# One-node rows of four slots in attention, and two side tasks moved to other stages of a graph and expert kernel

**Trace summary.** How to read it: one execution, slowest core, us unless ns; L and a number is a source line. 1 busy time by engine, 2 the same in 40 slices (tenths; PEclk the granted TensorE clock), 3 DMA queues, 4 the chain that set the end, 5 groups by cost and what they waited for, 6 DMA issues and landing times. The chain is left out here.

```text
span 1817.7 us, 25365 instructions
## 1 busy us (share of the span) xinstructions
PE 1510.8 (83%) x6860; PEld 920.2 (51%) x6861; DVE 1121.1 (62%) x2293; ACT 613.3 (34%) x1855; POOL 841.5 (46%) x1048
## 2 busy tenths in 40 slices
PE   3577756699993999999994857999999999679998
PEld 2466544344551444444443644666666666345554
DVE  7895334389961111211124857898888899379895
ACT  2376765301110000000001115666666667311110
POOL 2377667611103777672003337777777776000000
PEclk9788888899995999999997988999999999689999
DMA  8000000222205866666203212221222233200001
GB/s 323 1 1 1 1 1 1 75 81 74 55 25 210 297 211 211 210 216 223 92 23 122 72 47 59 59 57 55 55 55 58 58 54 40 113 6 12 35 23 44
DMA packets 61126, 152.41 MB, mean 84 GB/s; under 512 B 15737, under 2 KB 26992, under 8 KB 60918
## 3 DMA queue, kind: packets, MB, share of 16 engines
q1 hardware_dynamic: 28950, 91.81, 14.0%
q0 software_dynamic: 17664, 37.51, 9.0%
q10 hardware_dynamic: 14432, 22.16, 3.7%
HBM read 116.83 MB, written 34.43 MB: 83 GB/s over the span
## 5 line engine op out<-in xcount | busy, mean ns | idle before, releaser
L1126 PE MATMUL hidden_ps<-ixing_and_expert_weights,token_turned 128*128 x544 | 238.5, 597 | 0.4 <-issue 0.3
L1455 POOL DMA_INDIRECT left_of_edge<-left_rows,gather_index x200 | 192.3, 962 | 86.6 <-issue 47.1
L1084 POOL DMA_INDIRECT edge_rows<-edge_row,address x160 | 188.5, 1178 | 80.5 <-issue 67.9
L431 POOL TENSOR_TENSOR mix<-mix,ixing_and_expert_weights 128x256 f32 x224 | 162.6, 726 | 77.9 <-POOL mix L431 50.5
L694 PE MATMUL slot_product<-ixing_and_expert_weights 128*128 128x256 f32 x448 | 138.2, 456 | 72.5 <-ACT ixing_and_expert_weights L621 69.7
L1558 ACT ACTIVATE edge_value<-left_of_edge,edge_value 128x64 f32<-128x64 f32 x800 | 195.8, 336 | 0.1
L1200 DVE TENSOR_TENSOR expert_hidden<-hidden_ps,expert_bias 128x512 f32<-128x512 f32 x17 | 11.8, 692 | 260.0 <-PE hidden_ps L1126 260.0
L1126 PEld LDWEIGHTS hidden_ps<-ixing_and_expert_weights,token_turned 128*128 128x128 f32 x544 | 102.9, 192 | 124.2 <-issue 124.2
L694 PEld LDWEIGHTS slot_product<-ixing_and_expert_weights 128*128 128x128 f32 x448 | 95.5, 226 | 109.4 <-ACT ixing_and_expert_weights L613 56.4
L881 PE MATMUL node_product<-mix,ixing_and_expert_weights 128*128 128x512 f32 x320 | 143.8, 605 | 6.0 <-PEq L99 6.0
L1490 DVE TENSOR_REDUCE slot_best<-score_spread_ps 128x4 f32<-128x512 f32 x200 | 137.0, 686 | 4.9 <-PE score_spread_ps L1615 4.6
(11 more groups left out here) (321 smaller groups left out, 2712.8 us busy)
## 6 DMA issues: line engine op xcount, KB each, us to landing
ixing_and_expert_weights<-in_L_ffn_w SPq DMA_DIRECT2D x8, 4096.0 KB, 16.4
expert_weight<-in_L_ffn_w SPq DMA_DIRECT2D x8, 2048.0 KB
token_rows<-mix SPq DMA_DIRECT2D x17, 512.0 KB, 15.0
slot_token<-token_rows ACTq DMA_DIRECT2D x17, 512.0 KB, 3.7
expert_rows<-expert_result ACTq DMA_DIRECT2D x17, 512.0 KB, 6.0
expert_bias<-in_L_ffn_b SPq DMA_DIRECT2D x16, 512.0 KB, 17.6
x_nodes<-in_x SPq DMA_DIRECT2D x9, 512.0 KB
out<-x_nodes SPq DMA_DIRECT2D x9, 512.0 KB
```

Of the source, the lines that this page charges most:

```text
L431: nc.gpsimd.tensor_tensor(mine, mine, sums[:, g // 2 % 2, g % 2:g % 2 + 1, :], ALU.add).then_inc(added, 1)
L1084: pool.indirect_dma_start(out=edge_rows, out_offset=bass.IndirectOffsetOnAxis(ap=raw.address[:, j:j + 1], axis=0), in_=raw.row[:, j, :], i ...
L1126: ins = pe.matmul(hidden_ps[:, j, cols], token_turned[:, j, k, :], weight1[:, buffer, k, cols], start=(k == 0), stop=(k == KT - 1))
L1455: pool.indirect_dma_start(out=left[:, j, k, :], out_offset=None, in_=left_rows, in_offset=bass.IndirectOffsetOnAxis(ap=index[:, j, k:k + 1 ...
```

**Timings so far.**

| quantity | before |
|---|---|
| median of three runs | 1822.85 us (1818.89 to 1823.91) |
| the profiled execution's own time | 1819.79 us |
| its span in the trace | 1817.7 us |
| PE busy | 1510.8 us (83%) |
| DVE busy | 1121.1 us (62%) |
| POOL busy | 841.5 us (46%) |
| ACT busy | 613.3 us (34%) |
| mean granted clock of PE | 0.923 of full speed |

**Reference program.**

```python
x = x + gnn(layernorm(x), edge_weight, bias)      # a 1024 x 1024 mixing matrix built from the edges
x = x + experts(layernorm(x))                     # top-1 of 8, each 1024 -> 2 x 512 -> 1024
x = x + attention(layernorm(x), edges)
x = x + fp4_feed_forward(layernorm(x))            # 1024 -> 352 -> 1024, blockwise quantised

# attention: every node also has an edge to itself
x = rmsnorm(x) * rms_w @ W_down                   # 1024 -> 256
xl, xr = (x @ Wl).reshape(n, 4, 64), (x @ Wr).reshape(n, 4, 64)
msg = xl[src] + xr[dst]
act = where(msg > 0, msg, 0.2 * msg)
e = einsum('ehd,hd->eh', act, att)
m = segment_max(e, dst)
p = exp(e - m[dst])
alpha = p / (segment_sum(p, dst)[dst] + 1e-16)
out = segment_sum(alpha[..., None] * xl[src], dst) @ W_up
```

**Patch.** A row of attention now belongs to one node: the edges of a node, its own included, fill consecutive rows of four slots, 128 rows to a group and 49 groups. The right side of a row comes by one-hot matmuls from two neighbouring tiles, the four slots share it, and the maximum is taken within the row. ACT multiplies the values of three slots and DVE those of the first. A new stage, merge_rows, finds each node's maximum by scans along the rows, fades each row's sum and adds the rows to their nodes. The linear part of the score is computed once for each node, in the projections. The place of an edge is its node's first slot plus its rank among the edges of the node. This rank comes from counts by block of 125 edges, made during mixing, plus comparisons within the block, made on DVE beside the first five expert tiles. The quantising of the last weights moves from mixing to the later expert tiles. The loops of attention and experts, rolled before, are written out.

```diff
+            def count_block(b):
+                pe.wait_ge(lo_hots, b + 1)
+                after(pe, counts_taken, b)
+                for k in range(RB):
+                    ins = pe.matmul(rank_ps[:, k * HIS:(k + 1) * HIS], lo_hot[:, b % HOTS, k, :], hi_hot[:, b * RB + k, :],
+                                    start=True, stop=True)
+                ins.then_inc(counted, 1)
+
+            def sum_rows():
+                pe.wait_ge(rows_ready, 1)
+                pe.matmul(rows_ps[:, 0:HIS], c.before[:], rows_f[:], start=True, stop=True)
+                pe.matmul(rows_ps[:, HIS:2 * HIS], c.ones[:], rows_f[:], start=True, stop=True).then_inc(rows_summed, 1)
+
+            def find_block(b):
+                pe.wait_ge(lo_turns, b + 1)
+                if b == 0:
+                    pe.wait_ge(places_ready, 1)
+                after(pe, picks, 2 * b - 1)
+                for k in range(RB):
+                    ins = pe.matmul(rank_ps[0:RP, k * 2 * HIS:(k + 1) * 2 * HIS], lo_turned[:, b % 2, k * RP:(k + 1) * RP],
+                                    place[:, :, :, b * RB + k], start=True, stop=True)
+                ins.then_inc(found_ready, 1)
...
+            def place_nodes():
...
+            def turn(b):
+                dve.wait_ge(row_here[b % 2], 16 * (b // 2 + 1))
+                after(dve, found_ready, b - 1)
+                nc.vector.tensor_scalar(lo_turned[:, b % 2, :], lo_row[:, b % 2, :], c.part[:, 0:1], None, ALU.is_equal
+                                        ).then_inc(lo_turns, 1)
+
+            def pick(b):
+                mine = slice(b * RB, (b + 1) * RB)
+                dve.wait_ge(found_ready, b + 1)
+                nc.vector.tensor_tensor(picked[:, b % 2, :, :, :],
+                                        rank_ps[0:RP, 0:RB * 2 * HIS].rearrange("p (k v h) -> p k v h", k=RB, v=2),
+                                        spread(hi_hot[:, mine, :], 2, 2), ALU.mult).then_inc(picks, 1)
+                dve.wait_ge(picks, 2 * b + 1)
+                nc.vector.tensor_reduce(found[:, b % 2, :, :], picked[:, b % 2, :, :, :], AX.X, ALU.add).then_inc(picks, 1)
+                dve.wait_ge(picks, 2 * b + 2)
+                nc.vector.scalar_tensor_tensor(raw.base[:, mine], found[:, b % 2, :, 0], 256.0, found[:, b % 2, :, 1], ALU.mult, ALU.add)
 
...
+    COMPARED = RBLOCKS // 2
+    pieces_of = {g: range(2 * (g - COMPARED), min(2 * (g - COMPARED) + 2, len(pieces))) for g in range(COMPARED, XS)}
...
+            for b in range(RBLOCKS):
+
+                after(pool, compared, b - 1)
+                pool.dma_start(node_row[:, b % 2, :], node_rows[b * RB * RP:(b + 1) * RB * RP].partition_broadcast(RP)
+                               ).then_inc(node_row_here[b % 2], 16)
+            pool.wait_ge(addressed, 1)
+            for k in range(RK):
+                pool.indirect_dma_start(out=table, out_offset=bass.IndirectOffsetOnAxis(ap=address[0:RP, k:k + 1], axis=0),
+                                        in_=raw.entry[:, k, :], in_offset=None).then_inc(table_filled, 16)
+            for h in range(HIS):
+                rows = P if h < HIS - 1 else LAST
+                pool.indirect_dma_start(out=table, out_offset=bass.IndirectOffsetOnAxis(ap=address[0:rows, RK + h:RK + h + 1], axis=0),
+                                        in_=self_entry[0:rows, h, :], in_offset=None).then_inc(table_filled, 16)
...
+            def turn_piece(q):
+
+                kind, w, b, half = pieces[q]
+                rows = piece_rows(q)
+                pe.wait_ge(quantiser.done, q + 1)
+                after(pe, weights_taken, q)
+                for k in range(HB if kind == "wide" else FB):
+                    cols = P if kind == "wide" else min(P, FF - k * P)
+                    ins = pe.transpose(hidden_turned_ps[0:cols, k, 0:rows], level[0:rows, q % 2, k * P:k * P + cols], c.ident[0:rows, 0:rows])
+                ins.then_inc(weights_turned, 1)
...
+            def compare_block(b):
+
+                rank = Link(dve, rank_step)
+                rank.count = 2 * b + 2
+                mine = slice(b * RB, (b + 1) * RB)
+                dve.wait_ge(node_row_here[b % 2], 16 * (b // 2 + 1))
+                after(dve, compared, b)
+                rank(nc.vector.tensor_tensor(same, node_row[:, b % 2, :].rearrange("p (k e) -> p k e", k=RB),
+                                             spread(raw.node[:, mine], 2, RP), ALU.is_equal))
+                rank(nc.vector.tensor_tensor(same, same, spread(earlier, 1, RB), ALU.mult))
+                nc.vector.tensor_reduce(position[0:RP, mine], same, AX.X, ALU.add).then_inc(compared, 1)
+
...
+            for g in range(-1, XS):
+                if g >= 0:
+                    take_hidden(g, g % 2, g // 2)
+                    for b in (2 * g, 2 * g + 1):
+                        if b < RBLOCKS:
+                            compare_block(b)
+                    if g == COMPARED:
+                        address_edges()
+                    for q in pieces_of.get(g, ()):
+                        quantise(q)
+                if g + 1 < XS:
+                    find_expert("first")(g + 1, (g + 1) % 2, (g + 1) // 2)
+                    add_bias(g + 1, (g + 1) % 2, (g + 1) // 2)
+                    multiply(g + 1, (g + 1) % 2, (g + 1) // 2)
+                if g >= 0:
+                    find_expert("second")(g, g % 2, g // 2)
+                    take_result(g, g % 2, g // 2)
...
+            def take(t, j):
                 dve.wait_ge(sided, t + 1)
-                nc.vector.tensor_scalar(both[:, bass.ds(t, 1), :], sides_ps[:, j:j + 1, :], 1.0, None, ALU.mult).then_inc(sides_taken, 1)
-
...
+                nc.vector.tensor_tensor(linear[:, j, :, :], both[:, t, :, 0:HD], spread(low_att[:], 1, 2), ALU.mult).then_inc(linears, 1)
+                dve.wait_ge(linears, 2 * t + 1)
+                nc.vector.tensor_reduce(both[:, t, :, HD:HE], linear[:, j, :, :].rearrange("p s (h d) -> p s h d", h=NH), AX.X, ALU.add
+                                        ).then_inc(linears, 1)
+                dve.wait_ge(linears, 2 * t + 2)
...
+            def match_rows():
+
+                dve.wait_ge(broadcast, 16)
+                for side in range(2):
+                    nc.vector.tensor_scalar(row.hot[:, side, :], row_lanes, float(side * P), c.part[:, 0:1], ALU.subtract, ALU.is_equal)
...
+    ZB, VB, OWN = 4, 2, 1
...
+            for g in range(NG):
+
+                after(pool, values, g - ZB + 1)
+                after(pool, scaled, g - ZB + 1)
...
+                    pool.indirect_dma_start(out=left[:, g % ZB, k, :], out_offset=None, in_=left_rows,
+                                            in_offset=bass.IndirectOffsetOnAxis(ap=c.table[:, g, k, 0:1], axis=0)
+                                            ).then_inc(here[g % ZB], 16)
...
+            def make_values(g):
+                act.wait_ge(scored, g + 1)
+
+                after(act, sums, g - VB + 1)
+                nc.scalar.activation(value[:, g % VB, :, :, HW], score[:, g % VB, :, :], ACT.Exp).then_inc(exps, 1)
+                act.wait_ge(exps, g + 1)
+                for k in range(OWN, SLOTS):
+                    for h in range(NH):
+                        ins = nc.scalar.mul(value[:, g % VB, k, h, 0:HW], left[:, g % ZB, k, h * HW:(h + 1) * HW],
+                                            value[:, g % VB, k, h, HW:HW1])
+                ins.then_inc(scaled, 1)
+
+            def take_sums(g):
+                act.wait_ge(sums, g + 1)
+                nc.scalar.copy(row.sums[:, g, :], sum_ps[:, g % 2, 0:NH * HW1]).then_inc(taken, 1)
+
+            for g in range(NG + 1):
...
+            def score_edges(g):
+                link = Link(dve, step)
+                link.count = g * STEPS
+                dve.wait_ge(here[g % ZB], (g // ZB + 1) * SLOTS * 16)
+                dve.wait_ge(rights, g + 1)
+                nc.vector.tensor_tensor(message[:], left[:, g % ZB, :, :], spread(right_ps[:, g % 2, 0:HE], 1, SLOTS), ALU.add
+                                        ).then_inc(added, 1)
+                dve.wait_ge(added, g + 1)
+
+                after(dve, exps, g - VB + 1)
+                now = score[:, g % VB, :, :]
+                link(nc.vector.tensor_copy(now, message[:, :, HD:HE]))
+                link(nc.vector.scalar_tensor_tensor(message[:, :, 0:HD], message[:, :, 0:HD], 0.0,
+                                                    spread(high_att[:, 0:HD], 1, SLOTS), ALU.max, ALU.mult))
+                link(nc.vector.tensor_reduce(part[:], message[:, :, 0:HD].rearrange("p k (h d) -> p k h d", h=NH), AX.X, ALU.add))
+                link(nc.vector.tensor_tensor(now, now, part[:], ALU.add))
+                link(nc.vector.tensor_reduce(row.best[:, g, :], now.rearrange("p k h -> p h k"), AX.X, ALU.max))
+                nc.vector.tensor_tensor(now, now, spread(row.best[:, g, :], 1, SLOTS), ALU.subtract).then_inc(scored, 1)
+
+            def make_values(g):
+                dve.wait_ge(exps, g + 1)
```

(141 more changed lines are left out.)

915 lines of the change are left out of this document (519 added, 396 removed).

**After the run.** The edit cost 0.67% of the run time.

The kernel became slower, by 0.7%: 1833.62 us (median of 8, 1826.86 to 1837.07) against 1818.99 us (median of 8, 1815.57 to 1823.91), a ratio of 1.0067 with a 95% interval of 1.0047 to 1.0088. The range of the prediction, 1665 to 1772 us, missed it by 62 us. Times here are medians of a kernel's runs, and one run, 1866.89 us with the pieces' turns moved behind the second products, lay 1.9% above the fastest of its kernel, so it is left out of that median, and of its trace only what waits for what is read.

What follows compares the result with a forecast made beforehand. Attention was taken as bound by DVE at 5.2 us a row, the experts by POOL's late scatters, mixing by PE. Attention -140, scatters +30, projection +10, mixing -7 took 1820 to 1713 us; predicted 1715, range 1665 to 1772.

Steps and rivals of the forecast that it cites:

- Attention: Attention stage: 365 us instead of 505, -140, from the work on rows, filling and the new merge.
- The sum by rows: Attention: 49 rows of work at 5.2 us each with gaps, three DVE passes among them, plus 15 us filling: 270 us.
- The merge: End of attention: some 25 us of scans and turns, then 49 additions of about 1.4 us apiece: 95 us.
- The way to end slower: Attention: PE's lower clock or queued gathers make a row 7.5 us; with merge 140, experts another 25: 1895 us; slower 0.05.
- Mixing: Mixing stage: DVE's quantising is exchanged for counting, and PE nearly fills the stage anyway: -7 us.
- The experts: Expert stage: POOL's scatters start later, near 718 us, and the reload ends near 996 us: +30 us.
- POOL's scatters: Experts: begin only when ranks are compared, near 718 us; 170 of them end near 990, the reload near 996: +30.
- PE's turns of the quantised pieces: Experts: PE's turns of the quantised weights hide behind the scatters and reload; no time of their own was added.
- The projections: Projection stage: row one-hots are gained on DVE, +10 us.

**Why the prediction was wrong.**

**Main cause.** Two side tasks were put into the in-order streams of PE and DVE at places where each waits for the other or for memory. Moving the ranks' work behind half a tile of products, with no work removed, took the kernel from 1833.6 to 1764.7 us; loading the raw weight pieces a tile earlier took it to 1796.7 us; both together to 1727.3 us; and with the second piece's turn moved too, 1701.9 us. These 132 us are of order and buffers, not of work, and they hide what attention won: the 17.6 us by which the trace grew are 174 us of loss in mixing and in the experts against 157 us of gain in attention, and 0.6 us of the other stages. What is left of the quantising after all of these edits is 15 us (with two of them and the quantising left out, 1687.3 us).

**Attention: right.** Forecast were 365 us in the place of 505; it took 348.2. The sum by rows held almost to the term: 49 rows of work from 1255.4 us to 1507.3 are 5.14 us each, where 5.2 was said, with three passes of 1220 to 1232 ns on DVE. The merge took 81 us from its first instruction, where 95 was said. The way to end slower that the prediction named, PE at its lower clock in the thinner loop, came half: the granted clock fell to 0.80, from 0.93, yet DVE stayed the fuller engine (290 us busy of 348, PE 233), and a row still took 5.14 us.

**Mixing: the step that failed first.** The prediction said that mixing exchanges DVE's quantising for counting while PE nearly fills it anyway, for -7 us; it measured +81.3. It compared busy times (PE near full, DVE relieved), and as busy times both held: PE had been busy for 183 of 204 us, and DVE's busy time fell from 166 to 126 us. What it left out is that a new pair of dependences ran PE to DVE and back in one tile. DVE stood up to 17.5 us a tile at the router's scores that PE makes at the end of its next tile, and PE stood 5.5 to 7.5 us ahead of its products for the pick behind that. Of the 81 us, 45.5 are added idle time of PE and 22.3 are slower products (166.1 us for the same 320, from 143.8; with the shift they take 144.9), and the rest is the finds and counts, less the quantised turns that went. The shift by one place gave 74.7 us of the stage back; at 210.6 us it is then 6.6 us longer than before the change, and that is what the exchange put at -7 us costs with nearly all of the alternation gone (PE still waits 5.8 us for the picks).

**The experts: right about the scatters, wrong about what would end the stage.** The prediction let the stage end with POOL's scatters, +30 us, and PE's turns of the quantised pieces hide behind them; it measured +92.3, and POOL was idle for the last 62 of them. The scatters themselves came as said: they began 161 us after the tokens were placed, where 162 was said, and the reload behind them was issued 440 us after that, where the forecast had it done by then. Had they ended the stage, 5 us behind that issue, it would have lost 35 us in the place of 30. Without the quantising they do end it, and somewhat earlier, at +16. The mistake was to price the pieces by PE's turns alone. Three things came with them. The raw pieces were loaded just ahead of use into buffers that had only then come free, beside 6 MB of expert weights, and DVE waited 108 us for them: 38 us of the stage, as the earlier loads show. The second piece shared a PSUM bank with the hidden turn, so PE waited for ACT at the start of each tile and then ran its first products in 15.7 us instead of 13.9 in most of these tiles: 24 us, as the moved turn shows. The remaining 16 us, down to the run without pieces, are nearly all in the scatters: with the moved turn the tiles end the stage only 2 us behind them; and the reload is issued 435.4 us after the tokens were placed, against 421.3 without the pieces (a scatter takes 1216 ns against 1178, and the issue between the 160 of them 66.5 us against 58.3). That is 38, 24, 16 and the floor of 16: 94, for the 92.3 that were measured.

**The projections** were put at +10 us for the one-hots and took +2.5, a size that changed nothing.

Rivals. That the ranks' work itself lengthens mixing is refuted: it is all there in the kernel of 1764.7 us. That PE's place for the first turn of a piece holds the experts back is not borne out: with the turns behind the second products and the loads still late, the kernel took 1841.1 us. But a wait for ACT's store came into the chain there, so a small share of the place is not excluded; with the loads early and the turn where it was, PE's waits ahead of these turns fell from 23.6 to 2.8 us. That the lower clock is a cause of its own is not borne out either: it came and went with the waits. What in the pieces (their transfers, DVE's work, ACT's issues) makes the scatters slower was not taken apart.

**What to carry to other kernels.**

Before a side task is woven into engines that run in order, draw for one tile which engine's instruction waits for which, through the neighbouring tiles too: a chain that went PE, DVE, PE within a tile made a stage of 204 us 81 us longer here, although both engines looked idle for a good part of it, and one place of shift, with products between the two, took nearly all of that away. A side load is priced by its time to landing beside the transfers of its stage, and is issued a whole tile ahead; four buffers used in place gave that in the memory of two and two. A side task also takes a bank and a staging buffer from the main chain: let its last use lie as far as possible from the main chain's next.

**What the runs showed of the hardware.**

A wait of PE costs more than its length. The granted clock in the kernel after, in the wait at the head of one mixing tile, in the first half of the products and in the second:

```profile
521.90:529.40 7.50, 0.04 (x2) 0.04 (x1) 6.44 (x9) 0.71 (x2) 2.85 (x2) 0.59 0.00 0
531.10:541.00 9.90, 9.90 (x20) 4.23 (x20) 1.81 (x4) 0.00 (x0) 0.00 (x0) 0.71 0.33 103
541.90:549.00 7.10, 7.10 (x21) 3.27 (x19) 0.00 (x0) 0.00 (x0) 0.00 (x0) 1.00 0.01 2
```

After 7.5 us of idleness the first 9.9 us run at 0.71 of full speed, a mixture of the two levels of 1.2 and 2.4 GHz, and the next half at 1.00. Much shorter gaps were enough in the experts: with the loads early, after 1.66 and 1.52 us of idleness, with 1.1 us of turns between them, the first 7.3 us of the products ran at 0.77, and the rest at 1.00.

```profile
978.70:986.00 7.30, 7.28 (x13) 3.22 (x14) 6.69 (x16) 0.59 (x1) 1.62 (x2) 0.77 1.13 352
986.00:994.20 8.20, 8.20 (x20) 3.56 (x19) 0.81 (x2) 0.00 (x0) 6.24 (x6) 1.00 0.25 68
```

In other tiles of the same kernel gaps of the same size left the products at 14.0 us, so it is not every time. The Trainium skill, page "TensorE: Matmul & The Clock Gate", section "Loop structure matters more than you think", says that it is the loop's nest that decides whether the matmuls keep the full clock, and shows a wait for a DMA in the loop as the bad case. The trace agrees, with waits for DVE and ACT in the place of the DMA: 166.1 us for products that take 144.9 us without the waits.
